# A fused tokenizer, retention and expert kernel: the second norm behind the masks, `near` and state in a new order, decays local to a chunk, and more row work on ScalarE

## The chip, the cores and the metric

The kernel runs on one core of one Trainium2 chip. Its engines are TensorE (matrix products, PE in the rows), VectorE (DVE), ScalarE (ACT), GpSimd (POOL) and SyncE (SP), which only issues transfers; each works through its own list of instructions in order, and semaphores tie them together. The metric is the device time of one execution, in microseconds (us). Less is better.

## The reference

For 32 images: 196 patches of 16x16x3 pixels are embedded in 256 numbers (with a bias and a position), and 128 rows of text are appended, so S = 324 tokens of D = 256. Then a retention layer, and then experts:

```
h   = concat(embed(x) + be + pos, txt)
z   = layernorm(h)
q, k, v = z per head (8 heads of 32) times Wq, Wk, Wv
ret = ((q k^T) * D) v,  D[n, m] = gamma_head ** (n - m) for n >= m, else 0
ret = normalise(ret, per head) * gn_w + gn_b
g   = z @ W1;   h2 = h + (g * sigmoid(g) + ret) @ W2
y   = layernorm(h2)
p   = softmax(y @ gate^T over 8 experts); each expert takes its 81 best tokens of an image
out = h2, plus p * (gelu(y[taken] @ w1) @ w2) added to the tokens taken
```

All is float32. The kernel makes many products out of float16 halves (a high and a low part), which is why operands such as `xT`, `xhl` and `wr` have two parts.

## The kernel before

**Three chunks.** The 324 tokens of an image are laid out as chunks of 98, 98 and 128 rows (`CH`). Retention is computed by chunk: inside a chunk as masked scores (`sc`) times `xh`, and from earlier chunks through a state (`sbd`) that is multiplied with `qT`. The decays are folded into operands: `qT` is the projection times `dq` = gamma^n, `kT` is the normed input times `dk` = gamma^-n, `kt` (by GpSimd) times `kd`, all with n counted over the whole image, and `mask` is then only zeros and ones.

**Steps of an image.** `attention(i, p)` has one body per engine for each step p of image i. Step 0 embeds (bank 0 of `pa`); 1 turns the normed input `xh` into `xT` (high half by ScalarE, L1009; low half by VectorE, L1224) and `kT` (L1226); 2 projects q; 3 computes the gate, its tanh on ScalarE (`th`, which shares a tile with `oT`, L1019) and `s2` = (th + 1) g on VectorE (L1236); 4 computes the state into bank 0 (L735, it waits for `s2`, which reads that bank) and `sbd`; 5 and 6 are the scores and their masks (L745, L1209); 7 is the retention product, its copy `rT` and three column copies that prepare the next image's pixels (`take_left`, L1000 to 1002); 8 multiplies by Wv, squares (ScalarE, L1027), sums (VectorE, L1264) and normalises into `rn` (L1270); 9 turns `rn` and makes `oT` = rn * gn + `s2b` (L1279), where `s2b` is `s2` with weight and shift, made by GpSimd (L1529); 10 multiplies by W2, to which the folded gate is appended. `post(i)` adds the residual into `h2`, takes `far`, the gate's part that comes through W2 (from bank 3), and measures the rows. `norm2(i)` (`second_norm`) finds the inverse root in nine small dependent operations, writes the logits `lg` = (far) * rs2 and the normed rows `xs` (L1135). Step 11 copies the high half of `xs` on ScalarE (L1034, "hi copy"), subtracts the low half on GpSimd (L1534) and stores both by SP. Step 12 is `near` of the NEXT image: the gate's part that comes from the normed input (TensorE L800, VectorE L1287 to 1292). The scores wait for it, as both use bank 3.

**Order.** `attention_steps()` writes the order out by hand, and each step has a gap (`GAP`) in which expert work is put. For image i it is: 5, 6, 7 of i; 8 of i; 0 of i+1; 9 of i; norm1 of i+1; 10 of i; 1 and 2 of i+1; `post` of i; 3 of i+1; `norm2` of i; 4 of i+1; 11 of i; 12 of i (`near` of i+1). All engines walk through the same list. Before the experts begin, `WARM` puts products in that only keep TensorE's clock up.

**Groups.** Images form groups of 2, 4, 4, 4, 4, 4, 4, 4, 2 (`SIZES`). After a group's last image `softmax` takes its logits; the choice of the 81 best runs as 11 rounds of three VectorE instructions (`choose`, L1364 to 1367) spread over the first two images of the next group, then `pack` (L1377) holds the choice, TensorE turns it (`turn_index`, L868) and `idx` (L1390) lets GpSimd fetch rows. `plan()` spreads the 8 experts of a group over the gaps of the following four images, in proportion to the gaps; a window opens (`opens`) at step 7 or 12 of a group's second image.

**Experts.** For expert e TensorE runs 8 column blocks of the first product (L902, six instructions each, banks 0 and 1 of `pf` in turn), ScalarE makes Gelu (L1041) and the high half (L1049), VectorE the low half (L1418, "split"), and TensorE the second product (L924), which waits for no Gelu any more. Block m of the first product waits for the Gelu of block m-2, and a Gelu for the split of the pair of blocks two before, since `h1f` holds two pairs. ScalarE's Gelus stand in its one list between the steps of the images, so whatever ScalarE waits for there holds them up.

## Time and profile before

| | us |
|---|---|
| median of 3 runs (lowest, highest) | 1917.38 (1915.35, 1919.94) |
| profiled execution, its own time | 1916.5 |
| its span from first to last instruction | 1913.4 |
| TensorE busy | 1657.8 (87%) |
| VectorE busy | 1333.6 (70%) |
| ScalarE busy | 786.9 (41%) |
| GpSimd busy | 766.2 (40%) |
| mean granted clock of TensorE | 0.957 of full speed |

Busy times come from the profile of one execution. The time of the execution is 3.1 us more than the span. Where a row says `<-` behind an idle time, it names what the engine waited for last. Line numbers (L902) are those of the kernel before.

### The profile page before, as it was taken

The page shows a single profiled execution, that of the slowest core. Times are in us where ns is not written, and L with a number is a line of the kernel's source. Part 1 is how long each engine was busy: PE and PEld are TensorE (multiplying, and loading weights), DVE is VectorE, ACT ScalarE, POOL GpSimd, SP SyncE. Part 2 cuts the span into 40 slices and gives each one's busy share as a digit, 9 for nine tenths or more (in the row PEclk, how much of TensorE's full clock was granted, in tenths as well). Part 3 has the DMA queues.
Part 4 walks back from the last instruction along what each step waited for, and adds up shares of the span by engine and source line. Part 5 has one row for each costly group of instructions (what it writes and reads, how often), then busy time and mean ns, then how long its engine had stood idle before and what let it go on. Part 6 is the DMA issues. An engine that isn't in the chain of part 4 may idle for free. (4 is left out here: it accounts for less than half of the span.)

```text
span 1913.4 us, 38597 instructions
## 1 busy us (share of the span) xinstructions
PE 1657.8 (87%) x15178; PEld 1284.4 (67%) x15178; DVE 1333.6 (70%) x3507; ACT 786.9 (41%) x1486; POOL 766.2 (40%) x598
## 2 busy tenths in 40 slices
PE   3876777668998899899998999989988999799887
PEld 2544666557776677677776777667767777566676
DVE  3778787896688777966687668866796567654332
ACT  0221343433443344434443444344444445255464
POOL 0100322125442464335432554246533553365364
PEclk9988888889999999999999999999999999899999
DMA  9975588648876798768874887589876875356575
GB/s 130 199 151 96 84 194 201 138 139 170 172 172 150 147 195 171 165 112 181 178 173 100 182 182 174 141 158 188 183 150 129 175 160 158 97 166 176 146 235 148
DMA packets 215469, 304.64 MB, mean 159 GB/s; under 512 B 60642, under 2 KB 189882, under 8 KB 196858
## 3 DMA queue, kind: packets, MB, share of 16 engines
q1 hardware_dynamic: 139186, 123.86, 37.7%
q10 hardware_dynamic: 20552, 135.65, 21.2%
q0 software_dynamic: 55552, 42.68, 14.1%
q8 instruction: 120, 1.97, 0.4%
q14 instruction: 59, 0.48, 0.1%
HBM read 242.52 MB, written 59.41 MB: 158 GB/s over the span
## 5 line engine op out<-in xcount | busy, mean ns | idle before, releaser
L902 PE MATMUL pf<-xin,wr 128*128 128x324 f16 (+1 forms) x3456 | 486.3, 289 | 66.4 <-ACT h1f L1041 61.2
L1574 POOL DMA_INDIRECT out_dram<-y,slout x200 | 354.9, 1775 | 414.9 <-ACT y L1069 266.8
L924 PE MATMUL pf<-h,wr 128*128 128x324 f16 (+1 forms) x3456 | 464.5, 292 | 0.0
L902 PEld LDWEIGHTS pf<-xin,wr 128*128 128x128 f16 x3456 | 311.7, 98 | 197.9 <-issue 58.4
L924 PEld LDWEIGHTS pf<-h,wr 128*128 128x128 f16 x3456 | 320.4, 100 | 112.7 <-issue 0.3
L1559 POOL DMA_INDIRECT xg<-x_split,idx x256 | 276.7, 1081 | 259.1 <-DVE idx L1390 170.9
L1041 ACT ACTIVATE h1f<-pf,wsc 128x324 f32<-128x324 f32 (+1 forms) x576 | 277.1, 497 | 236.0 <-PE pf L902 174.7
L1418 DVE SCALAR_TENSOR_TENSOR h<-h1f,wsc,h 128x648 f16<-128x648 f32 (+1 forms) x288 | 250.3, 879 | 150.6 <-ACT h L1049 148.0
L1058 ACT COPY yT<-pf 128x324 f32<-128x324 f32 (+1 forms) x144 | 56.9, 398 | 367.5 <-PE pf L924 367.5
L661 PE MATMUL pa<-we,xt 128*98 128x256 f32 x768 | 176.2, 387 | 0.0
L1049 ACT ACTIVATE h<-h1f,wsc 128x648 f16<-128x648 f32 (+1 forms) x216 | 167.4, 775 | 7.0
L661 PEld LDWEIGHTS pa<-we,xt 128*98 128x98 f32 x768 | 166.3, 245 | 2.4
L1209 DVE TENSOR_TENSOR sc<-pa,cst 98x784 f32<-98x784 f32 (+1 forms) x96 | 98.4, 1053 | 49.4 <-PE pa L745 49.4
L1069 ACT ACTIVATE y<-pf,gs 128x256 f32<-128x256 f32 (+1 forms) x200 | 79.1, 462 | 97.8 <-PE pf L935 97.8
L1264 DVE TENSOR_REDUCE ss<-sq 128x16 f32<-128x512 f32 x64 | 32.3, 546 | 121.9 <-ACT sq L1027 121.3
L1529 POOL TENSOR_SCALAR s<-s,undo,gn 128x324 f32<-128x324 f32 x64 | 43.7, 764 | 179.8 <-DVE s L1236 172.3
L785 PE MATMUL pa<-w2g,oT 128*128 128x264 f32 (+2 forms) x512 | 97.8, 346 | 14.9 <-DVE oT L1279 14.9
L1543 POOL TENSOR_TENSOR kt<-xh,cst 98x512 f32<-98x512 f32 x32 | 44.5, 1392 | 138.1 <-DVE xh L1135 115.6
L745 PE MATMUL pa<-qT,kT 32*98 32x98 f32 (+1 forms) x1536 | 60.2, 292 | 42.5 <-DVE near L1292 41.6
L785 PEld LDWEIGHTS pa<-w2g,oT 128*128 128x128 f32 x512 | 78.8, 198 | 24.6 <-DVE oT L1279 17.4
L745 PEld LDWEIGHTS pa<-qT,kT 32*98 32x98 f32 (+1 forms) x1536 | 48.5, 191 | 59.3 <-issue 53.5
L1534 POOL TENSOR_TENSOR xhl<-xs,xhl 128x768 f16<-128x768 f32 x32 | 66.8, 2086 | 42.7 <-ACT xhl L1034 32.8
(165 smaller groups left out, 2159.0 us busy)
## 6 DMA issues: line engine op xcount, KB each, us to landing
wr<-w_split ACTq DMA_DIRECT2D x128, 1024.0 KB, 6.6
xt<-in_x_dram SPq DMA_DIRECT2D x160, 196.0 KB
xt<-in_x_dram SPq DMA_DIRECT2D x96, 189.0 KB
w_split<-wr SPq DMA_DIRECT2D x16, 1024.0 KB, 5.0
raw<-in_L_ffn_w_dram SPq DMA_DIRECT2D x24, 512.0 KB, 8.6
xe<-in_x_dram SPq DMA_DIRECT2D x32, 196.0 KB
out_dram<-h SPq DMA_DIRECT2D x32, 196.0 KB
x_split<-xhl SPq DMA_DIRECT2D x32, 196.0 KB
```

Source lines behind the costliest of these rows:

```text
L661: last = pe.matmul(pa[0:HP, 0, D * c:D * (c + 1)], patches(xt, j, c), we[:, j, :], start=j == 0, stop=j == ES - 1)
L745: last = pe.matmul(pa[0:n, r, o:o + n], kT[a, hf, t0:t0 + n], qT[a, hf, t0:t0 + n], start=True, stop=True)
L785: last = pe.matmul(pa[:, bank, o:o + d1 - d0], oT[:, hf, t0:t0 + P], w2g[:, hf, d0:d1], start=hf == 0, stop=hf == DH - 1)
L902: last = pe.matmul(pf[:, m % 2, 0:n], wr[:, e % 2, 0, wp, o:o + P], xin[:, e % 2, hf, xp, 0:n], start=k == 0, stop=k == 5)
L924: last = pe.matmul(pf[:, 2 + dh, 0:n], wr[:, e % 2, 1, wp, o:o + P], hidden(e)[:, hp, f, :], start=k == 0, stop=k == 3 * FO - 1)
L1041: act.activation(h1f[:, m // 2 % 2, m % 2, 0:n], pf[:, m % 2, 0:n], ACT.Gelu, scale=wsc[:, e % NE, 0:1])\
L1049: act.activation(hidden(e)[:, 0, f - 1:f + 1, :], h1f[:, m // 2 % 2, :, 0:n], ACT.Copy, scale=wsc[:, e % NE, 1:2]).then_inc(c_hh, 1)
L1069: act.activation(y[0:n, e % 2, c, :], pf[0:n, bank, o:o + D], ACT.Copy, scale=gs[0:n, group_of(e) % 2, e % NE, c:c + 1]).then_inc(c_y, 1)
L1209: return dve.tensor_tensor(dst, src, m, ALU.mult)
L1418: dve.scalar_tensor_tensor(hidden(e)[:, 1, f - 1:f + 1, :], pair, scale, hi, ALU.mult, ALU.subtract)\
L1559: pool.indirect_dma_start(out=xg[0:CAP, e % 2, s, :], out_offset=None, in_=scr_x[g % 3][0:SIZES[g] * S], in_offset=bass.IndirectOffsetOnAx ...
L1574: pool.indirect_dma_start(out=out_rows, out_offset=bass.IndirectOffsetOnAxis(ap=slout[0:n, g % 2, e % NE, c:c + 1], axis=0), in_=y[0:n, e ...
```

## The change

1. **Order.** `norm2` and step 11 of image i-1 now stand behind the masks of image i, ahead of its step 8, if image i isn't the first of its group; for a group's last image they stand right behind step 4 of the next. Step 12 is gone: `near` is made in step 4, ahead of the state. Its gap and that of step 11 are now one gap of 3 behind step 4, and three clock-keeping products per image at the beginning are gone.
2. **State.** It goes to bank 2 of `pa` and no longer waits for `s2`; the scores wait for `s2` instead.
3. **Decays.** n is counted inside a chunk. `mask` becomes one of 128 columns per head, which holds gamma^-m as well; `kT` is a plain copy, made by ScalarE behind `xT`, and VectorE makes the low half of `xT` out of `kT`, no longer out of PSUM. The second state is the first times gamma^98 (`full`) plus the new one: two instructions in place of one.
4. **ScalarE.** It also makes `s2b` (2 instructions, in step 5) and the normed rows `xs` (3 instructions, in step 11, from `rs2` and the new `nb2` = -mean * rs2 of VectorE).
5. **Small things.** W1 and W2 are loaded by SP's queue rather than ScalarE's; `project_q` takes the low half of `xT` last and waits for it only then; `small` and `mean_of` share the tile `sc`; several waits follow the new order.

The diff, cut to its core (`pe`, `act`, `dve` and `pool` are the lists of TensorE, ScalarE, VectorE and GpSimd):

```diff
-GAP = {1: 1, 2: 5, 3: 3, 4: 4, 5: 3, 6: 5, 7: 4, 8: 3, 9: 5, 10: 3, 11: 1, 12: 2}
-WARM = {1: 3, 2: 10, 3: 4, 4: 7, 6: 7, 7: 5, 8: 3, 10: 9, 12: 3}
+GAP = {1: 1, 2: 5, 3: 3, 4: 4, 5: 3, 6: 5, 7: 4, 8: 3, 9: 5, 10: 3, 11: 3}
+WARM = {1: 3, 2: 10, 3: 4, 4: 7, 6: 7, 7: 5, 8: 3, 10: 9}
...
         choose(i, "mask")
+        if s:
+            put(0, ("norm2", i - 1))
+            put(0, ("attn", i - 1, 11))
         put(GAP[8], ("attn", i, 8), i, 8)
...
             put(GAP[3], ("attn", i + 1, 3))
-        put(0, ("norm2", i), i, "norm2")
+        choose(i, "norm2")
         if more:
             put(GAP[4], ("attn", i + 1, 4), i, 4)
         elif g:
             choose(i, 4)
-        put(GAP[11], ("attn", i, 11))
+        if i + 1 == FIRST[g + 1]:
+            put(0, ("norm2", i))
+            put(0, ("attn", i, 11))
+        put(GAP[11], ("gap", i))
         if g and s == 0 and not calm(g - 1):
             put(0, ("index", g - 1))
-        put(GAP[12], ("attn", i, 12))
...
-    return step[2] == (12 if calm(GROUP[step[1]][0] - 1) else 7)
+    g, s = GROUP[step[1]]
+    return (s, step[2]) == ((2, 4) if calm(g - 1) else (1, 7))
...
                 def project_q(i):
-                    pe.wait_ge(c_xT, i + 1)
                     pe.wait_ge(c_k, i + 1)
...
                 def state(i):
                     pe.wait_ge(c_kt, i + 1)
-                    pe.wait_ge(c_s2, i + 1)
+                    if i:
+                        pe.wait_ge(c_far, i)
...
                     elif p == 4:
+                        route_near(i)
                         state(i)
-                        if i == 0:
-                            route_near(0)
                     elif p == 5:
                         pe.wait_ge(c_state, 2 * i + 1)
+                        pe.wait_ge(c_s2, i + 1)
                         pe.wait_ge(c_near, i + 1)
+                        g, s = GROUP[i]
+                        if g and s == 1 and not calm(g - 1):
+                            pe.wait_ge(c_idx, g)
...
                         act.activation(xT[:, 0, :, :], pa[:, 0:2, 0:S], ACT.Copy, scale=XS).then_inc(c_xThi, 1)
+                        act.copy(kT[:, :, :], pa[:, 0:2, 0:S]).then_inc(c_k, 1)
...
+                    elif p == 5:
+                        act.wait_ge(c_s2, i + 1)
+                        for hf in range(DH):
+                            last = act.activation(s2b[:, hf, :], s2[:, hf, :], ACT.Identity,
+                                                  bias=gn[:, 1, hf:hf + 1], scale=unw)
+                        last.then_inc(c_s2b, 1)
...
                     elif p == 11:
+                        act.wait_ge(c_nb2, i + 1)
+                        if i:
+                            act.wait_ge(c_lo, i)
+                        for c in range(3):
+                            last = act.activation(xs[:, c, :], h2[:, i % 2, c, :], ACT.Identity, bias=nb2[:, c:c + 1],
+                                                  scale=rs2[:, c:c + 1])
+                        last.then_inc(c_xs, 1)
                         act.wait_ge(c_xs, i + 1)
...
-                    m = mask[0:n, 0:n].unsqueeze(1).unsqueeze(1).broadcast_to([n, HPH, 2, n])
+                    m = mask[0:n, :, 0:n].rearrange("p (h r) n -> p r h n", h=2)
...
                         dve.wait_ge(c_xThi, i + 1)
-                        dve.scalar_tensor_tensor(xT[:, 1, :, :], pa[:, 0:2, 0:S], XS, xT[:, 0, :, :],
+                        dve.wait_ge(c_k, i + 1)
+                        dve.scalar_tensor_tensor(xT[:, 1, :, :], kT[:, :, :], XS, xT[:, 0, :, :],
                                                  ALU.mult, ALU.subtract).then_inc(c_xT, 1)
-                        dve.tensor_tensor(kT[:, :, :], pa[:, 0:2, 0:S], dk, ALU.mult).then_inc(c_k, 1)
...
                     elif p == 4:
+                        take_near(i)
                         dve.wait_ge(M_ST, i + 1)
...
-                        dve.tensor_tensor(sbd[:, :, 1, :], sbd[:, :, 1, :], sbd[:, :, 0, :], ALU.add)\
-                            .then_inc(c_state, 1)
+                        for hf in range(DH):
+                            last = dve.scalar_tensor_tensor(sbd[:, hf, 1, :], sbd[:, hf, 0, :], full[:, hf:hf + 1],
+                                                            sbd[:, hf, 1, :], ALU.mult, ALU.add)
+                        last.then_inc(c_state, 1)
...
                 def second_norm(i):
                     dve.wait_ge(c_mv2, i + 1)
+                    if i:
+                        dve.wait_ge(c_xs, i)
...
-                    if i:
-                        dve.wait_ge(c_hi, i)
-                        dve.wait_ge(c_lo, i)
-                    normalise(h2[:, i % 2, :, :], mv2, rs2, xs, c_xs)
+                    dve.scalar_tensor_tensor(nb2[:, :], mv2[:, :, 0], -1.0, rs2[:, :], ALU.mult, ALU.mult)\
+                        .then_inc(c_nb2, 1)
...
-                    elif p == 3:
-                        pool.wait_ge(c_s2, i + 1)
-                        if i == 0:
-                            pool.wait_ge(c_ready, 1)
-                        for hf in range(DH):
-                            last = pool.tensor_scalar(s2b[:, hf, :], s2[:, hf, :], unw, gn[:, 1, hf:hf + 1],
-                                                      ALU.mult, ALU.add)
-                        last.then_inc(c_s2b, 1)
```

## Rows read from the trace of the kernel before

**Rows 1.** Busy time by stretch, whole kernel: stretch, length, busy and instructions per engine, clock.

```profile
300.00:400.00 100.00, 67.88 (x641) 58.10 (x639) 86.81 (x225) 39.23 (x73) 24.55 (x19) 0.86 0.76 168
...
1100.00:1200.00 100.00, 96.54 (x904) 75.40 (x902) 75.33 (x197) 46.58 (x85) 51.87 (x39) 1.00 0.84 175
```

**Rows 2.** What TensorE waited for, whole span: total us, times, longest.

```profile
PE pf L902 <- ACT h1f L1041: 61.2, 63, 7.4
...
PE pa L745 <- DVE near L1292: 41.6, 14, 5.1
...
PE pa L868 <- DVE pack L1377: 28.6, 9, 7.5
...
PE pa L735 <- DVE s L1236: 13.4, 13, 2.9
```

**Rows 3.** Groups of instructions: busy us, mean ns of one, idle before.

```profile
L1226 DVE TENSOR_TENSOR kT<-pa,cst 128x648 f32<-128x648 f32 x32 | 26.3, 821 | 0.0
...
L1135 DVE TENSOR_SCALAR xs<-h,mv,rs 128x256 f32<-128x256 f32 x96 | 34.5, 415 | 0.3
...
L1022 ACT COPY rT<-pa 128x648 f32<-128x648 f32 x32 | 22.3, 698 | 103.0 <-PE pa L760 102.9
...
L1154 DVE SCALAR_TENSOR_TENSOR wv<-h1f,vsum,cst 128x128 f32<-128x128 f32 x2 | 0.6, 349 | 0.0
...
L1058 ACT COPY yT<-pf 128x324 f32<-128x324 f32 (+1 forms) x144 | 56.9, 398 | 367.5 <-PE pf L924 367.5
...
L1069 ACT ACTIVATE y<-pf,gs 128x256 f32<-128x256 f32 x128 | 53.6, 462 | 97.8 <-PE pf L935 97.8
```

**Rows 4.** End of image 14, first of its group: DVE, then PE, in order of time.

```profile
800.00 0.15 DVE L1113 TENSOR_SCALAR va<-mv 128x3 f32<-128x3 f32 x1
...
806.36 3.10 DVE L1292 TENSOR_TENSOR near<-near,std 128x24 f32<-128x24 f32 x1
...
809.61 1.36 PE L745 MATMUL pa<-qT,kT 32*98 32x98 f32 x32 [2.81 <-DVE near L1292]
```

**Rows 5.** Image 15, second of its group: ACT, DVE and PE.

```profile
823.97 0.52 ACT L1002 COPY xt<-xe 32x392 f32<-32x392 f32 x1
...
826.85 1.01 DVE L1264 TENSOR_REDUCE ss<-sq 128x16 f32<-128x512 f32 x2 [4.12 <-ACT sq L1027]
...
832.84 0.26 PE L868 MATMUL pa<-cst,pack 32*81 32x32 f32 x1 [2.18 <-DVE pack L1377]
```

**Rows 6.** Image 16, third of its group: DVE and PE.

```profile
881.43 1.01 DVE L1264 TENSOR_REDUCE ss<-sq 128x16 f32<-128x512 f32 x2 [7.05 <-ACT sq L1027]
...
887.43 0.86 DVE L1418 SCALAR_TENSOR_TENSOR h<-h1f,wsc,h 128x648 f16<-128x648 f32 x1
...
889.82 1.82 PE L902 MATMUL pf<-xin,wr 128*128 128x324 f16 x12
```

**Rows 7.** End of image 13, last of its group: PE and ACT.

```profile
748.04 0.99 PE L902 MATMUL pf<-xin,wr 128*128 128x324 f16 x6
...
751.72 0.99 PE L902 MATMUL pf<-xin,wr 128*128 128x324 f16 x6
...
753.48 1.82 PE L902 MATMUL pf<-xin,wr 128*128 128x324 f16 x12 [0.77 <-ACT h1f L1041]
...
752.10 0.81 ACT L1034 CAST xhl<-xs 128x768 f16<-128x768 f32 x1
```

**Rows 8.** Stretches behind two waits of TensorE; the granted clock is third from the end.

```profile
809.60:816.00 6.40, 6.39 (x72) 4.75 (x72) 4.70 (x7) 0.00 (x0) 0.00 (x0) 0.73 0.28 67
...
832.80:839.00 6.20, 6.16 (x34) 4.18 (x35) 1.98 (x7) 3.09 (x6) 0.00 (x0) 0.72 0.50 52
```

**Rows 9.** The first 450 us: waits from 190 to 450, then two instructions.

```profile
PE pa L745 <- DVE near L1292: 16.7, 5, 5.1
...
34.92 0.69 DVE L1217 TENSOR_TENSOR h<-pa,posb 98x512 f32<-98x512 f32 x1 [3.23 <-issue]
...
188.44 0.31 PE L868 MATMUL pa<-cst,pack 16*81 16x16 f32 x1 [7.47 <-DVE pack L1377]
```

More of the change, by code:

```diff
@@ L83 @@
 C_DQ = 0
-C_DK = C_DQ + DH * S
-C_KD = C_DK + DH * S
-C_MASK = C_KD + 2 * HEADS
-C_BD = C_MASK + P
+C_MASK = C_DQ + DH * S
+C_KD = C_MASK + HEADS * P
+C_FULL = C_KD + HEADS
+C_BD = C_FULL + DH
 C_ID = C_BD + P
@@ L418, in build @@
         rs2 = sb("rs2", [P, 3])
+        nb2 = sb("nb2", [P, 3])
         xs = sb("xs", [P, 3, D])
@@ L520, in build @@
             sem("c_" + n) for n in ("scA", "scB", "sq", "ss", "rg", "rn", "oT", "h2"))
-        c_st2, c_mv2, c_rs2, c_xs, c_hi, c_lo, c_std, c_near, c_far, c_lg = (
-            sem("c_" + n) for n in ("st2", "mv2", "rs2", "xs", "hi", "lo", "std", "near", "far", "lg"))
+        c_st2, c_mv2, c_rs2, c_nb2, c_xs, c_hi, c_lo, c_std, c_near, c_far, c_lg = (
+            sem("c_" + n) for n in ("st2", "mv2", "rs2", "nb2", "xs", "hi", "lo", "std", "near", "far", "lg"))
         c_soft, c_exp, c_prob, m_pT, c_val, c_top, c_pick, m_iT, c_idx = (
@@ L597, in _ @@
                 load_text(0)
+                for m in range(DH):
+                    sp.dma_start(aw32[:, RG + m, :, :], W1.rearrange("(h p) d -> p h d", h=DH)[:, :, P * m:P * (m + 1)])\
+                        .then_inc(d_mats, 16)
+                for hf in range(DH):
+                    sp.dma_start(w2g[:, hf, 0:D], W2[P * hf:P * (hf + 1), :]).then_inc(d_mats, 16)
                 sp.dma_start(posb[0:HP, :, :], pos[0].rearrange("(c p) d -> p c d", c=2)).then_inc(d_pos, 16)
@@ L713, in project_q @@
                         pe.wait_ge(c_ready, 1)
-                    for hf in range(DH):
-                        for n, (wp, xp) in enumerate(PASSES):
+                    for n, (wp, xp) in enumerate(PASSES):
+                        if xp:
+                            pe.wait_ge(c_xT, i + 1)
+                        for hf in range(DH):
                             last = pe.matmul(pa[:, hf, 0:S], aw[:, wp, AQ, hf, :], xT[:, xp, hf, :],
-                                             start=n == 0, stop=n == 2)
+                                             start=n == 0, stop=n == 2, skip_group_check=True)
                     last.then_inc(M_Q, 1)
@@ L848, in attention @@
                         mix(i)
-                    elif p == 12 and i + 1 < B:
-                        route_near(i + 1)
                 def turn_choice(g):
@@ L988, in load_attention_weights @@
                             act.dma_start(aw32[a, k, :, a], w.rearrange("(h r) d e -> r d h e", h=DH)[r]).then_inc(d_weights, 16)
-                    for m in range(DH):
-                        act.dma_start(aw32[:, RG + m, :, :], W1.rearrange("(h p) d -> p h d", h=DH)[:, :, P * m:P * (m + 1)])\
-                            .then_inc(d_mats, 16)
-                    for hf in range(DH):
-                        act.dma_start(w2g[:, hf, 0:D], W2[P * hf:P * (hf + 1), :]).then_inc(d_mats, 16)
                 def take_left(i):
@@ L1019, in attention @@
                         act.activation(th[:, :, :], pa[:, 0:2, 0:S], ACT.Tanh, scale=unth).then_inc(c_th, 1)
+                    elif p == 5:
+                        act.wait_ge(c_s2, i + 1)
+                        for hf in range(DH):
+                            last = act.activation(s2b[:, hf, :], s2[:, hf, :], ACT.Identity,
+                                                  bias=gn[:, 1, hf:hf + 1], scale=unw)
+                        last.then_inc(c_s2b, 1)
                     elif p == 7:
@@ L1281, in attention @@
                         last.then_inc(c_oT, 1)
-                    elif p == 12 and i + 1 < B:
-                        take_near(i + 1)
                 def take_near(i):
@@ L1523, in attention @@
                         pool.partition_all_reduce(aamr[:, :], aam[:, :], P, RADD_MAX).then_inc(c_aamr, 1)
-                    elif p == 3:
-                        pool.wait_ge(c_s2, i + 1)
-                        if i == 0:
-                            pool.wait_ge(c_ready, 1)
-                        for hf in range(DH):
-                            last = pool.tensor_scalar(s2b[:, hf, :], s2[:, hf, :], unw, gn[:, 1, hf:hf + 1],
-                                                      ALU.mult, ALU.add)
-                        last.then_inc(c_s2b, 1)
                     elif p == 11:
@@ L1612, in constants @@
     t = np.zeros((P, C_ALL), np.float32)
-    n, p = np.arange(S), np.arange(P)
+    p = np.arange(P)
+    n = np.concatenate([np.arange(k) for _, k in CH])
     for hf in range(DH):
@@ L1616, in constants @@
         t[:, C_DQ + S * hf:C_DQ + S * (hf + 1)] = per_row[:, None] ** n
-        t[:, C_DK + S * hf:C_DK + S * (hf + 1)] = per_row[:, None] ** -n.astype(np.float64)
-    for c in range(2):
-        t[0:HP, C_KD + HEADS * c:C_KD + HEADS * (c + 1)] = gamma[None] ** -(HP * c + np.arange(HP, dtype=np.float64))[:, None]
-    t[:, C_MASK:C_BD] = p[None] >= p[:, None]
+        t[:, C_FULL + hf] = per_row ** HP
+    for head in range(HEADS):
+        t[:, C_MASK + P * head:C_MASK + P * (head + 1)] = (p[None] >= p[:, None]) * gamma[head] ** -p[:, None].astype(np.float64)
+    t[0:HP, C_KD:C_FULL] = gamma[None] ** (HP - np.arange(HP))[:, None]
     t[:, C_BD:C_ID] = p[None] // HD == p[:, None] // HD
```

30 lines of the change are left out of this document (15 added, 15 removed).

## The prediction, made before the change was run

> **What bounds the kernel now.** I read the busy time by stretch first, then TensorE's waits, then the costliest groups, then the order of time for one group of four images. The 20 stretches show two regimes. From 450 to 1600 us they look like the second row, TensorE busy 96.5 of 100 us and VectorE 75; from 100 to 450 us like the first, TensorE at 68 and VectorE at 87 [rows 1]. So the middle is bound by TensorE, and only what makes TensorE wait counts; the beginning is bound by chains through VectorE. TensorE's waits name four places that the change touches: first expert products behind the Gelu of ScalarE, 61.2 us; scores behind `near`, 41.6; the turning of the indices behind `pack`, 28.6; the state behind `s2`, 13.4 [rows 2]. The middle repeats every 193 us or so, a group, so I work out one group and multiply.
>
> **What moves off VectorE.** The keys' multiplication, 0.82 us, and the three row operations of the second norm, 34.5 us over 32 images, so 1.08 each [rows 3]. Added are `nb2` (a tiny operation; the first of the norm took 0.15 [rows 4]) and two products of 128x128 instead of one sum: the nearest row has 349 ns each, so 0.1 to 0.3 more [rows 3]. VectorE loses 1.5 to 1.8 us per image. ScalarE gains: a copy like `rT`, 0.70; two rows for `s2b` and three for `xs`. For a row with a per-partition scale the nearest is 462 ns at 256 columns [rows 3], and the three overlap, so I take 1.4 us for `xs` (lower bound 1.08, VectorE's own; upper 1.7, if the second pointer costs a fifth more) and 1.1 for `s2b`. ScalarE's load goes from 41% to about 46%: its total does not matter, its order does. The key copy follows `xT` and `s2b` the scores of chunks 0 and 1; both are followed by second expert products, ahead of whose `yT` copies ScalarE idles 367.5 us, 5.1 for each of 72 experts [rows 3]. So both cost nothing. If that cover were gone each would hold the Gelus behind it by its own length. GpSimd loses `s2b`, which nobody waits for.
>
> The Trainium skill (ScalarE: Activation LUTs, What ACT_TABLE_LOAD costs) puts a further pointer operand at about 93 ns. By it the three rows take about 1.6 us instead of 1.4, and my sum would rise by some 4 us.
>
> **End of an image, first of a group (image 14).** VectorE runs without a gap; its second norm lies from 800.0 to 803.3 ahead of `sbd` and `near`, and TensorE's scores wait 2.81 us for `near` until 809.61 [rows 4]. With the norm gone, `near` before the state, and the state no longer behind `s2` (0.7 us of wait), `near` and `sbd` are done near 802.7 and the scores find all at 805.3. Gain 2.81, 0.7 (a short one of the 13 waits for `s2`), and 0.8 for the hi copy that leaves this place (the 63 waits for a Gelu are 1 us each on average [rows 2]): 4.3. Behind the wait the granted clock is 0.73 for 6.4 us [rows 8], part of the time at 1.2 GHz: 0.27 x 6.4 = 1.7 more. Gain 6.0. Its own norm comes one image later.
>
> **Second of a group (image 15).** The norm of image 14 (2.1 us: nine steps of 0.2 with their gaps, `lg`, `nb2`) now follows three selection rounds and ends near 824.9, in VectorE's idle 4.12 us. ScalarE is free at 824.5, when its third column copy ends [rows 5]. It then does `xs` 1.4 and the hi copy 0.81 [rows 7] ahead of two Gelus and the squares: everything through squares, sums, `rn`, last round and `pack` is 2.7 late. TensorE already waits 2.18 for `pack` [rows 5] and will wait 4.9. At this image's end a stall of 1.1 behind the hi copy goes. Net +1.6; the clock is down there already (0.72 [rows 8]).
>
> **Third (image 16).** The norm lies in an idle 7.05 us, but ScalarE's 2.15 us delay the squares; the sums start at 883.6 instead of 881.43, and the split at 887.43 moves to 889.6. The Gelu that needs its buffer then ends at 891.0, and TensorE's product of 889.82 [rows 6] starts 1.2 later. Against it goes the 0.77 stall behind the hi copy. Net +0.45.
>
> **Last (image 13).** The same +1.2 in its middle. At its end the norm may not be put off, as the softmax needs it, and it now stands behind the state. TensorE ends `near` and state at 750.2; `sbd` and the two products last to 751.7, the norm to 753.8, `xs` and the copy to 756.0. All this time ScalarE stands at the head of its queue with the Gelu of the products of 749.8 behind it, which before ran at 750.8. TensorE can do two blocks, to 751.8, and must wait for that Gelu, until 756.7: 4.9 us, where the block of 751.72 had no wait, and only 0.77 before the next [rows 7]. With the clock at the same price 1.8 more: +1.2 + 4.9 - 0.8 + 1.8 = 7.1. Late next are the scores of image 14, by as much.
>
> **Sum of the middle.** Five firsts -30, six seconds +10, six thirds +3, six lasts +42: +25. Near the end, image 30 gains its norm and keys on a VectorE that is the chain, -4.
>
> **The first 450 us.** Of the 41.6 us of waits for `near` 16.7 lie from 190 to 450 us, and TensorE waits 7.47 for the first `pack` [rows 9]. Taking 3.3 us of norm and 0.75 of keys out of VectorE's chain gains, for images 0 to 6: 3.6, 1.7, 4.5, 4.5, 4.0, 1.0, 4.0 = 23.3 (3.3 + 0.75 where VectorE is the chain, up to 0.5 more where the state waited for `s2`; 1.7 and 1.0 at images 1 and 5, the last of their groups, where only `near` and the keys get out of the way and the norm stays). The middle of images 1, 3, 4 and 5 gives back 3.3, 2.7, 1.5 and 3.6: ScalarE's `xs` and copy, 2.2, stand before the squares, and reductions and splits leave VectorE no gap, so that up to 2.1 of norm come on top: 11.1. Net -12, and 3 for the clock: -15. The three clock-keeping products that go lie inside waits: nothing. W1 and W2 move to SP's queue ahead of position, bias and decays, and the second load of constants grows by 188 KB; what waits on these has 3.23 us of VectorE's idle as cover [rows 9]. Gone, it would cost the excess once, 1 to 2 us. SP's wait for the halves now stands ahead of the next image's loads, but these have an image's length.
>
> **Total.** +25 - 4 - 15 = +6. The profiled execution took 1916.5 us, 3.1 over its span and 0.9 under the median of the runs, so 1922.5 in its own time and 1923 as a median. A kernel within 0.2%, 3.8 us, can't be told from no change.
>
> **Rivals.** (1) The start gives back nothing: if reductions and splits leave the norm of images 1 to 5 an idle slot and the squares are not late, the start gains 23 plus the clock of 5 stalls, about 30, not 15. Then 1917 + 25 - 4 - 30 = 1908. It decides from 21 us of gain on. For it speaks that VectorE is at 87% there [rows 1]; against, that TensorE waits there for `oT` too, behind the squares. (2) VectorE is slowed by GpSimd. `near` took 3.10 us instead of 0.2 in image 14 [rows 4]; now `xT`'s second half reads two tensors of SBUF, and GpSimd's 2.1 us subtraction falls beside the sums. Were the chain to `rn` 1.5 us later in 12 thirds and lasts, 18 us: 1941. The Trainium skill (GPSIMD Engine Reference, Key points) says that GpSimd shares its SBUF interfaces with VectorE and contends with VectorE instructions of two SBUF inputs; by that rule the slow `near` agrees. (3) It doesn't do what it says in time: ScalarE's new work hides everywhere, also at a group's end, because VectorE is earlier than I count, while the start's gains are lost in its ends: 1917.
>
> **Chances.** Forecast 0.40, (1) 0.30, (2) 0.13, (3) 0.17. The forecast's own range is 1917 to 1931: group's end 3 to 6 us, and the unknown rows. The range for 8 in 10 reaches over (1) and most of (2): 1903 to 1938. Faster by over 0.2%: nearly all of (1) and a little of (3) and the forecast, 0.34; within: 0.20; slower 0.46.
>
> **What would show it.** Right: scores no longer wait for `near`, the state not for `s2`; waits for the Gelu of 4 to 5 us once in four images, just behind the state; the wait for `pack` near 4.9 in the middle; the gap of VectorE before the sums shorter. Wrong: ScalarE's `xs` ends before 753 in an image like 13, or the rows take under 1 us; or the stretches from 100 to 450 us shrink by over 20.

## The result: 6.1% slower, and where the time went

The changed kernel took 2035.6 us (median of 4 runs, 2032.7 to 2036.2) against 1917.8 of the kernel before beside it: a ratio of 1.061 (95% interval 1.059 to 1.063), 118 us more. Forecast were 6 more, with a range up to 21. The lean to slower was right, the size was not, and most of what made it slower was in no term. One execution of run 10 below fell into a slower state of the chip (3230 us) and is left out of its time.

The long stretch from 450 to 1700 us, first of the changed kernel, then of the kernel before (columns as in [rows 1]):

```profile
450.00:1700.00 1250.00, 1114.21 (x9765) 854.97 (x9766) 763.37 (x2123) 569.10 (x1050) 476.45 (x355) 0.93 0.73 149
```

```profile
450.00:1700.00 1250.00, 1165.11 (x10686) 901.59 (x10687) 907.58 (x2378) 548.49 (x1014) 572.29 (x439) 0.98 0.75 161
```

In the same 1250 us TensorE did 9765 instructions instead of 10686. Per instruction it was busy 114.1 ns (1114.21 / 9765) where it had been 109.0, and idle 13.9 ns where it had been 7.9. For 10686 instructions that is 54 us of slower running and 64 us of standing still. Almost half of the loss is not in any wait: it is the clock, 0.93 granted instead of 0.98, in stretches behind waits. The whole kernel shows the same: TensorE was busy 1709.8 us with 15169 instructions, after 1657.8 us with 15178.

TensorE's waits over the whole span, changed kernel (us in total, times, longest):

```profile
PE pf L918 <- ACT h1f L1066: 80.1, 49, 8.2
PE pf L898 <- ACT h1f L1066: 56.3, 54, 3.5
PE pa L884 <- DVE pack L1403: 42.4, 8, 8.1
PE pa L870 <- DVE prob L1372: 23.5, 5, 4.7
```

`near` and `s2` of [rows 2] are gone, as intended. First products behind a Gelu rose from 61.2 to 80.1, `pack` from 28.6 to 42.4. Two are new in this size: the transposes of gathered rows (L898) behind a Gelu, and `turnp`'s products (L870) behind `prob`, five times 4.7.

The groups that answer to [rows 3], changed kernel (busy us, mean ns of one, idle before):

```profile
L1053 ACT ACTIVATE xs<-h,nb,rs 128x256 f32<-128x256 f32 x96 | 50.6, 590 | 55.6 <-DVE nb L1351 55.3
...
L1035 ACT ACTIVATE s<-s,gn,undo 128x324 f32<-128x324 f32 x64 | 38.2, 643 | 5.2 <-DVE s L1261 5.2
...
L1021 ACT COPY kT<-pa 128x648 f32<-128x648 f32 x32 | 22.2, 693 | 0.0
...
L1273 DVE SCALAR_TENSOR_TENSOR sbd<-sbd,cst 128x128 f32<-128x128 f32 x64 | 19.6, 349 | 1.1
...
L1317 DVE TENSOR_TENSOR near<-near,std 128x24 f32<-128x24 f32 x32 | 6.2, 193 | 1.1
...
L1083 ACT COPY yT<-pf 128x324 f32<-128x324 f32 (+1 forms) x144 | 57.0, 399 | 283.9 <-PE pf L940 283.9
```

None of these explains 118 us: ScalarE gained 104 us of work (890.9 busy, 786.9 before; forecast 3.2 an image, 102) and still has 283.9 us of idle ahead of its `yT` copies.

**What the order shows.** The planner writes one list. Between step 4 of image 14 and `turnp` of group 3 it holds this; fE.k is block k of the first product of expert E, gE one half of its gather transposes, sE a quarter of its second product, and 14.5 is step 5 of image 14:

```
before: 14.4 f19.5 13.11 f19.6 13.12 soft f19.7 f20.0 f20.1 EXP 14.5 PROB g21 g21 s19 s19 14.6 s19 s19 14.7 TURNP
after:  14.4 norm2 13.11 f19.7 f20.0 f20.1 soft g21 g21 s19 14.5 s19 s19 14.6 s19 f20.2 f20.3 14.7 EXP PROB TURNP
before: ... f18.4 to f18.7 13.9 norm1 f19.0 f19.1 g20 13.10
after:  ... f18.6 f18.7 f19.0 f19.1 g20 13.9 norm1 g20 s18 13.10
```

`opens` moved from step 12 to step 4 for the six windows in the middle (`calm` marks their groups), so each of these begins three units of gap earlier, and all of its blocks stand elsewhere against the image. `exp` is put behind the next f.1 after `soft`; that f.1 now comes ahead of `soft`, so `exp`, `prob` and `turnp` stand in a row. The end of image 13 in the changed kernel, TensorE, then ScalarE and VectorE (start, length, engine, idle before):

```profile
766.50 0.70 PE L898 MATMUL pf<-ident,xg 81*128 81x81 f16 x8 [3.54 <-ACT h1f L1066]
...
789.04 1.82 PE L918 MATMUL pf<-xin,wr 128*128 128x324 f16 x12
796.34 1.80 PE L918 MATMUL pf<-xin,wr 128*128 128x324 f16 x6 [5.48 <-ACT h1f L1066]
...
816.62 0.72 PE L870 MATMUL pa<-cst,prob 98*32 98x98 f32 x3 [4.69 <-DVE prob L1372]
```

```profile
793.41 1.58 ACT L1053 ACTIVATE xs<-h,nb,rs 128x256 f32<-128x256 f32 x3 [4.46 <-DVE nb L1351]
...
814.08 1.28 ACT L1111 ACT_TABLE_LOAD   x1
815.38 0.28 ACT L1111 ACTIVATE lexp<-ldif 128x96 f32<-128x96 f32 x1
```

```profile
815.69 0.32 DVE L1367 TENSOR_REDUCE lsum<-lexp 128x12 f32<-128x96 f32 x1 [8.03 <-ACT lexp L1111]
```

The wait of 5.48 is the one that was forecast as 4.9: ScalarE stands at `xs` for `nb` with the Gelu behind it. The other two were not: the exponential comes only after `rT`, three column copies and a table load, and TensorE waits 4.69 for it; and the gather transposes wait 3.54 for a Gelu in the middle of the image. That Gelu is late because VectorE is: with ScalarE idle for 3.99 us, it waits for a split, which stands on VectorE behind the sums, `rn` and the next image's rows, and the sums had waited 7.72 us for the squares, which stand on ScalarE behind `xs` and the hi copy:

```profile
758.52 1.01 DVE L1291 TENSOR_REDUCE ss<-sq 128x16 f32<-128x512 f32 x2 [7.72 <-ACT sq L1045]
...
764.87 0.86 DVE L1442 SCALAR_TENSOR_TENSOR h<-h1f,wsc,h 128x648 f16<-128x648 f32 x1
```

```profile
765.82 0.95 ACT L1066 ACTIVATE h1f<-pf,wsc 128x324 f32<-128x324 f32 x2 [3.99 <-DVE h L1442]
```

The forecast had this path, in the third and the last image, at 1.2 us, with the blocks of before behind it. Behind each of the three waits the clock is low:

```profile
766.50:772.00 5.50, 5.50 (x35) 4.13 (x36) 4.63 (x16) 1.11 (x2) 0.00 (x0) 0.50 1.04 234
796.30:802.20 5.90, 5.79 (x66) 3.98 (x66) 4.70 (x7) 2.87 (x5) 3.36 (x3) 0.69 0.60 219
816.60:822.40 5.80, 5.78 (x34) 4.62 (x34) 4.81 (x16) 3.68 (x7) 1.96 (x2) 0.67 0.04 4
```

At 0.50, all at 1.2 GHz, twelve instructions of a second product take 3.44 us (at 768.66) instead of 1.81 (at 774.97).

The second image of the group (image 15) answers to [rows 5]; VectorE, then TensorE:

```profile
854.23 0.18 DVE L1317 TENSOR_TENSOR near<-near,std 128x24 f32<-128x24 f32 x1
...
877.09 1.01 DVE L1291 TENSOR_REDUCE ss<-sq 128x16 f32<-128x512 f32 x2 [4.99 <-ACT sq L1045]
```

```profile
883.38 0.34 PE L884 MATMUL pa<-cst,pack 32*81 32x32 f32 x1 [5.39 <-DVE pack L1403]
```

`near` takes 0.18 us and nobody waits for it [rows 4]; VectorE waits 4.99 for the squares where it had waited 4.12, and TensorE waits 5.39 for `pack` where it had waited 2.18. The forecast had 4.9.

### The profile page after: what moved, and what is told of

The parts are those of the page before. It is cut to its first block and busy times, and to the rows that moved or that the text cites. A ratio compares the mean times of both kernels' runs of the same rounds, so it can differ in the third digit from the quotient of the medians.

```text
span 2034.0 us, 38673 instructions
## 1 busy us (share of the span) xinstructions
PE 1709.8 (84%) x15169; PEld 1312.5 (65%) x15169; DVE 1247.8 (61%) x3443; ACT 890.9 (44%) x1678; POOL 712.6 (35%) x534
## 5 line engine op out<-in xcount | busy, mean ns | idle before, releaser
L918 PE MATMUL pf<-xin,wr 128*128 128x324 f16 (+1 forms) x3456 | 501.7, 296 | 88.0 <-ACT h1f L1066 80.1
L940 PE MATMUL pf<-h,wr 128*128 128x324 f16 (+1 forms) x3456 | 482.1, 297 | 0.0
L918 PEld LDWEIGHTS pf<-xin,wr 128*128 128x128 f16 x3456 | 320.1, 100 | 231.9 <-ACT h1f L1066 80.2
L1442 DVE SCALAR_TENSOR_TENSOR h<-h1f,wsc,h 128x648 f16<-128x648 f32 (+1 forms) x288 | 236.8, 824 | 171.3 <-ACT h L1074 167.9
L1083 ACT COPY yT<-pf 128x324 f32<-128x324 f32 (+1 forms) x144 | 57.0, 399 | 283.9 <-PE pf L940 283.9
L1550 POOL TENSOR_TENSOR xhl<-xs,xhl 128x768 f16<-128x768 f32 x32 | 52.5, 1641 | 316.0 <-ACT xhl L1059 301.5
L1559 POOL TENSOR_TENSOR kt<-xh,cst 98x512 f32<-98x512 f32 x32 | 35.8, 1120 | 286.6 <-DVE xh L1160 272.7
L898 PE MATMUL pf<-ident,xg 81*128 81x81 f16 x1024 | 68.4, 218 | 64.9 <-ACT h1f L1066 56.3
L1020 ACT ACTIVATE xT<-pa 128x648 f16<-128x648 f32 x32 | 22.7, 708 | 205.0 <-PE pa L680 204.8
L898 PEld LDWEIGHTS pf<-ident,xg 81*128 81x128 f16 x1024 | 54.8, 109 | 85.1 <-issue 57.8
L1250 DVE SCALAR_TENSOR_TENSOR xT<-kT,xT 128x648 f16<-128x648 f32 x32 | 26.6, 832 | 106.0 <-ACT kT L1021 106.0
```

The costliest lines, as they stand in the source:

```text
L898: last = pe.transpose(turned[:, hf, part, s, 0:CAP], xg[0:CAP, e % 2, s, o:o + P], ident16[0:CAP, 0:CAP])
L918: last = pe.matmul(pf[:, m % 2, 0:n], wr[:, e % 2, 0, wp, o:o + P], xin[:, e % 2, hf, xp, 0:n], start=k == 0, stop=k == 5)
L940: last = pe.matmul(pf[:, 2 + dh, 0:n], wr[:, e % 2, 1, wp, o:o + P], hidden(e)[:, hp, f, :], start=k == 0, stop=k == 3 * FO - 1)
L1083: last = act.copy(yT[:, dh, 0:n], pf[:, 2 + dh, 0:n])
L1442: dve.scalar_tensor_tensor(hidden(e)[:, 1, f - 1:f + 1, :], pair, scale, hi, ALU.mult, ALU.subtract)\
```

## The experiments

The kernel before was measured anew beside each set of runs, so kernels are compared by their ratio to it; "+21 us" is the ratio less 1, times 1917. Kernel 7 is the kernel of run 7, and so on. The stretch from one image's embedding to the next gives the place of a loss within a group (us, median of the groups between images 10 and 29), beside how much later than before the embedding of image 10 began. A column is named by the image whose end the stretch holds: "last" runs from the embedding of a group's first image to that of its second, since step 9 and all behind it of the last image before come after that embedding.

| kernel | ratio | us | at image 10 | last | first | second | third |
|---|---|---|---|---|---|---|---|
| before | 1 | 0 | 0 | 48.9 | 55.5 | 54.6 | 48.3 |
| changed | 1.061 | +117 | +9.8 | 68.1 | 50.2 | 56.4 | 54.1 |
| 1 old places | 1.011 | +21 | -10.5 | 55.9 | 49.6 | 56.9 | 50.6 |
| 7 last norm ahead of step 4, rows on VectorE | 0.991 | -18 | -20.6 | 53.5 | 49.6 | 56.8 | 49.1 |
| 9 a third of the shift back | 1.020 | +38 | -5.1 | 57.6 | 49.4 | 58.2 | 49.8 |
| 11 norms in their old place | 0.989 | -21 | -10.2 | 49.0 | 54.9 | 54.7 | 48.7 |
| 14 first norm alone put off | 0.986 | -26 | -20.0 | 49.0 | 49.6 | 58.7 | 48.7 |
| 15 three neighbours mended | 1.029 | +55 | +0.3 | 59.2 | 51.4 | 55.7 | 52.0 |

**1. The changed kernel with the expert work where it was.**

```diff
-    if step[0] != "attn" or GROUP[step[1]][0] == 0:
+    if step[0] not in ("attn", "gap") or GROUP[step[1]][0] == 0:
...
-    return (s, step[2]) == ((2, 4) if calm(g - 1) else (1, 7))
+    return s == 1 and step[0:1] + step[2:] == (("gap",) if calm(g - 1) else ("attn", 7))
```

> The changed kernel with one edit in the planner: the window of expert work opens behind the gap after step 11's old place instead of at step 4, so that the expert products and gathers stand against the images' steps where they stood in the kernel before (by three units of the planner later than in the changed kernel). Theory A, the placement is the cause: the change put the ten blocks of a group 3 units earlier against the image, exp, prob and turnp came to stand back to back and the gathers directly behind blocks whose Gelus are held up; with the old places it should take back 75 to 100 of the 118 us, 1935 to 1960 us, near what the blind sum gave. Theory B, the placement is harmless and the norms behind masks and the group's end (rows waiting for nb2 on ScalarE) are the cause: 2015 to 2035 us. Theory C, the 108 us of new work on ScalarE are the cause wherever the blocks stand: 2015 to 2035 us too.

1937.7 us, ratio 1.0112 (1.0081 to 1.0144). Theory A holds; the place at which a window opens gives back 96 of 117 us. Its waits from 450 to 1700 us:

```profile
PE pf L918 <- ACT h1f L1066: 69.3, 41, 4.6
PE pa L884 <- DVE pack L1403: 26.2, 6, 4.7
PE pf L898 <- ACT h1f L1066: 6.2, 10, 3.3
```

No wait for `prob`, and the gather transposes wait 6.2 us (46.9 in the changed kernel in this stretch).

**2. The kernel before with the expert work where the change put it.** The reverse edit of `opens`, nothing else.

> The kernel before with the expert work placed as in the changed kernel (the window opens at step 4 of the group's third image) and nothing else of the change. Theory A: 60 to 100 us slower than before, 1975 to 2020 us, with exp, prob and turnp back to back and a new wait of TensorE of 3 to 5 us for prob once in each group of four. Theories B and C: 1912 to 1925 us, since no operation has changed.

2013.8 us, 1.0501 (1.0475 to 1.0527), +96 us without one changed operation. The same two waits appear, in the same stretch:

```profile
PE pf L903 <- ACT h1f L1042: 47.0, 18, 4.1
PE pf L883 <- ACT h1f L1042: 30.2, 29, 2.5
PE pa L857 <- DVE prob L1347: 23.5, 5, 4.7
PE pa L869 <- DVE pack L1378: 13.1, 5, 2.6
```

Runs 1 and 2 agree on 96 us from both sides. Theories B and C fall as the main cause.

**3. Exponentials early in the changed kernel.**

```diff
-        elif owed is not None and not ready and step[0] == "mm1" and step[2] == 1:
+        elif owed is not None and not ready and (step[0] == "mm1" and step[2] == 1
+                                                 or step[0] == "mm2" and step[2:] == (0, 0)):
```

> The changed kernel, expert work where the change put it, but the exponentials of the group's softmax stand behind the first second-product block after soft and prob behind step 5, instead of both right ahead of turnp. If the wait for prob (23.5 us in five waits) and what is late behind the exponentials on ScalarE are a large part of the loss, 1995 to 2015 us; if that is one symptom and the Gelus and gathers lose the rest alone, 2015 to 2030 us; if the placement does not matter, 2030 to 2040 us.

2006.0 us, 1.0470 (1.0442 to 1.0498): 27 us by ratio. The 23.5 us of wait for `prob` are gone with the slow clock behind them; the gathers' waits for a Gelu rose from 46.9 to 54.5 us.

**4. Kernel 1 with a group's last norm ahead of step 4.**

```diff
         choose(i, "norm2")
+        if i + 1 == FIRST[g + 1]:
+            put(0, ("norm2", i))
+            put(0, ("attn", i, 11))
         if more:
             put(GAP[4], ("attn", i + 1, 4), i, 4)
...
-        if i + 1 == FIRST[g + 1]:
-            put(0, ("norm2", i))
-            put(0, ("attn", i, 11))
```

> The kernel of the first run (old places of the expert work) with the second norm of a group's last image, and its step 11, ahead of step 4 of the next image instead of behind near and state. The blind forecast priced that order at 7.1 us in each of six groups (4.9 of a wait of TensorE for Gelus behind the state's and the norm's vector work and the rows on ScalarE, 1.8 of clock): by it 25 to 42 us less than the first run. Rival: the rows have to pass ScalarE before the softmax either way, so the wait only moves, within 8 us of the first run.

1931.5 us, 1.0068 (1.0039 to 1.0096), 6 us under kernel 1 beside it by the medians and 8 by ratio, with intervals that overlap. The rival holds: Gelu waits are 66.0 us in 43 after 69.3 in 41, and the stretch "last" is no shorter (56.8 after 55.9). That the norm stands behind the state is not what makes that wait long. The wait at the end of image 13 in kernels 1, 4, 7 and 11:

```profile
755.27 5.04 PE L918 MATMUL pf<-xin,wr 128*128 128x324 f16 x18 [4.62 <-ACT h1f L1066]
747.94 1.80 PE L918 MATMUL pf<-xin,wr 128*128 128x324 f16 x6 [4.29 <-ACT h1f L1066]
734.79 1.23 PE L918 MATMUL pf<-xin,wr 128*128 128x324 f16 x6 [3.58 <-ACT h1f L1059]
745.62 1.82 PE L914 MATMUL pf<-xin,wr 128*128 128x324 f16 x12 [1.07 <-ACT h1f L1055]
```

In the first three, step 11 stands right behind `norm2` in the list, so ScalarE stands idle at it until the norm is through, with a Gelu behind; in kernel 7, with the rows on VectorE, for 3.73 us:

```profile
733.47 0.83 ACT L1052 CAST xhl<-xs 128x768 f16<-128x768 f32 x1 [3.73 <-DVE xs L1153]
```

In kernel 11, as before the change, step 4 and four first-product blocks (f19.2 to f19.5) stand between the two, and the wait is 1.07.

**5. Exponentials late in the kernel before.** The condition that run 3 widened is made one that never holds, so `exp` and `prob` both stand at `turnp`.

> The kernel before, its expert work where it is, with one edit: the exponentials of the group's softmax and its probabilities both stand right ahead of turnp, as in the changed kernel, instead of exp behind a first-product block ahead of step 5 and prob behind step 5. If the late exponentials alone cost what taking them forward gave back in the third run (29.6 us), 1942 to 1952 us, with the wait of TensorE for prob; if they cost only where the Gelus are held up as well, 1917 to 1930 us; if they are most of the placement's price after all, 1975 us or more.

1943.5 us, 1.0138 (1.0095 to 1.0181), +26 us, with

```profile
PE pa L856 <- DVE prob L1346: 28.2, 6, 4.7
```

The same 27 us from the other side, within the interval.

**6. Step 5 ahead of the gathers.** A pass over the finished list moves `("attn", i, 5)` in front of gathers and a first second-product block.

> The changed kernel, with one edit in the order: step 5 (scores of chunks 0 and 1, masks, gate sum) ahead of the two gathers and the first second-product block that stood in front of it, so that it is TensorE's cover between first products 0 and 1 of an expert and the gather transposes that wait for their Gelus. exp and prob stay late. Gathers behind Gelus without cover are the second part of the placement's loss (waits of the gather transposes 46.9 us from 450 to 1700 us, 10.5 before): by that theory 30 to 60 us less than the changed kernel, 1975 to 2005 us, and the waits of the gathers fall under 25 us. Rival: the waits move to the next block that needs a Gelu, and the loss lies in where the image's chain falls: 2025 to 2040 us.

2024.2 us, 1.0549 (1.0510 to 1.0587): 12 us, just below the rival's range. The gather waits went from 46.9 us in 33 to 44.0 in 23 only, so mostly the rival holds: there are fewer of them, but longer ones.

**7. Kernel 4 with the normed rows on VectorE.**

```diff
-                        for c in range(3):
-                            last = act.activation(xs[:, c, :], h2[:, i % 2, c, :], ACT.Identity, bias=nb2[:, c:c + 1],
-                                                  scale=rs2[:, c:c + 1])
...
+                    normalise(h2[:, i % 2, :, :], mv2, rs2, xs, c_xs)
```

> The fourth kernel (old places, last norm ahead of near and state; 1931.5 us) with the normed rows computed on VectorE again, 1.08 us a time there instead of 1.58 on ScalarE, where the hi copy follows as before. If the rows on ScalarE are what lengthens the waits for Gelus and pack (66.0 and 24.8 us from 450 to 1700 us against 38.7 and 15.2 before), 1905 to 1920 us; if the hi copy's and the key copy's place is the cause, within 4 us of the fourth kernel; if VectorE is short of the 1.08 us in the first 450 us, the middle's gain and the start's loss offset each other and the time is 1925 to 1935 us with the images 0 to 7 10 us longer.

1900.7 us, 0.9908 (0.9871 to 0.9944): 31 us less by ratio, and faster than the kernel before. Its waits from 450 to 1700 us:

```profile
PE pf L918 <- ACT h1f L1059: 50.0, 37, 3.6
PE pa L884 <- DVE pack L1398: 22.5, 6, 4.0
PE pf L898 <- ACT h1f L1059: 5.3, 12, 1.8
```

ScalarE spends 1.58 us on what costs VectorE 1.07 (34.1 us over 32 images here), and it spends them ahead of Gelus that TensorE wants. Of the 31 us the profiles put 7 ahead of image 10 (-20.6 after -13.4); in the stretch "last" 3.3 go (53.5 after 56.8).

**8. Kernel 4 with the gate sum's weight and shift on GpSimd.** The two ScalarE instructions of step 5 go back to GpSimd's step 3.

> The fourth kernel with the gate sum's weight and shift on GpSimd again instead of ScalarE (1.29 us a time there). The blind forecast costed the move at nothing because the second expert products cover it: then within 3 us of the fourth kernel, 1928 to 1935 us. Rival: it stands ahead of the Gelus or score copies that TensorE waits for, 0.5 us and more in each image: 1905 to 1922 us. Other side: GpSimd's two operations slow VectorE's masks and are waited for by oT: over 1937 us.

1936.1 us, 1.0087 (1.0058 to 1.0116) beside 1.0068: no difference beyond the intervals, though 1 us above the range expected. Within the intervals that move was free, as forecast.

**9. The window opens one unit of three behind step 4.**

```diff
-        put(GAP[11], ("gap", i))
+        put(1, ("gap", i))
+        put(GAP[11] - 1, ("rest_of_gap", i))
```

on kernel 1.

> The changed kernel with the window of expert work opening one of the three units behind step 4 (the change: none, the kernel before and the first run: all three). The exponentials come to stand behind a first-product block by themselves, as in the third run. If the price grows evenly with the shift, two thirds of 98 us stay, about 2003 us. If it is made of single neighbours (exponentials, first products four and more in a row ahead of gathers while VectorE is at the sums of step 9), it is the third run's 2006 us or more, since the late exponentials are gone and the rest is still there: 2000 to 2030 us. If only the exponentials and step 5's place counted, 1950 to 1975 us.

1958.7 us, 1.0199 (1.0181 to 1.0218). A third of the shift gives back 79 of 96 us. The price does not grow evenly, so it matters which blocks come to stand beside which step; the number is that of the third case, though its reasons (exponentials and step 5) are too few, as runs 3 and 6 show.

**10. The changed kernel with the normed rows on VectorE.** The edit of run 7, on the changed kernel.

> The changed kernel, its expert work where the change put it, with the normed rows on VectorE again, as in the seventh run, which took 31 us from the fourth. If the two causes add, 2035.6 - 31 = 2000 to 2010 us; if the shifted places are so full of waits already that the rows hide in them, 2020 to 2036 us; if the rows on ScalarE are what makes the shifted places dear (the Gelus held up by them), 1960 to 1985 us.

1984.8 us, 1.0344 (1.0322 to 1.0366): 51 us less, where the same edit was worth 31 with the old places. That is just inside the third case: rows and shifted places together cost some 20 us more than apart, give or take about 10. (The 31 were taken from kernel 4, whose last norm stands ahead of step 4; here it stands behind.) From 450 to 1700 us the gathers' waits for a Gelu fell from 46.9 us, the longest 3.5, to

```profile
PE pf L898 <- ACT h1f L1059: 30.4, 34, 1.9
```

That fits the path seen at image 13, where the rows delay the squares, these the sums, and the sums the split that the Gelu waits for; the path was not shown apart from other Gelus that both hold up.

**11. Kernel 7 with all norms in their old place.**

> The seventh kernel (old places of the expert work, rows on VectorE; 1900.7 us), its second norm ahead of step 4 and step 11 behind it for every image, as in the kernel before, near and state still moved, keys and gate sum still on ScalarE. It shows what the norm behind the masks is worth: the blind terms have 3 us of norm leaving VectorE's chain in each first of a group and much of the start's 15 us: 1915 to 1930 us. Rival: near ahead of the state and the shorter keys bring it all and the norm's place nothing: 1898 to 1905 us.

1899.0 us, 0.9888 (0.9871 to 0.9904), the rival. The putting off brings the first of a group 5.3 us and costs the last 4.5 and the second 2.1 (table): in the middle it loses, and kernel 7 makes up for that ahead of image 10, where it is 10.4 us earlier (-20.6 and -10.2), so nothing is left in the sum. The 4.5 at the last need not come from the putting off: there step 11 went back behind step 4 as well (run 4). And kernel 11 keeps a cost that the kernel before had in `near`: beside GpSimd's subtraction its pair of `sbd` products takes 3.4 to 3.5 us at the end of five groups' first image, 1.9 to 2.4 in five more places, and 0.61 elsewhere.

```profile
L1262 DVE SCALAR_TENSOR_TENSOR sbd<-sbd,cst 128x128 f32<-128x128 f32 x64 | 42.0, 697 | 1.1
```

In kernel 7 the same products take 22.3 us. Kernels 7 and 11 are faster than the kernel before by what is left of the change: `near` ahead of a state in a bank of its own, decays inside a chunk, keys and gate sum on ScalarE, and the small things. These were not taken apart further.

**12 and 13. Step 9 ahead of the gather, without and with early exponentials.** A pass over the changed kernel's list moves a first gather that stands directly ahead of step 9 behind `norm1`.

> The changed kernel with one edit in the order: wherever the first gather of an expert stood directly ahead of step 9 (twice in each four images), it stands behind it, so that the turning of the sums lies between first product 1 and the gather transposes that wait for its Gelu, as in the ninth kernel. Exponentials stay late. If this neighbour is the unnamed part, 30 to 45 us less than the changed kernel, 1990 to 2006 us, and the longest wait of a gather falls from 3.5 to about 1.4 us. Rival: the wait moves to another Gelu, as in the sixth run: 2020 to 2036 us.

> The same with the exponentials early, as in the third run. If the two neighbours are what the ninth kernel mended, 1955 to 1975 us; if the twelfth kernel gains nothing, 1995 to 2010 us, and the rest is the even shift of all blocks.

2013.8 us, 1.0523 (1.0499 to 1.0547): 17 us, between the two cases; the longest gather wait fell from 3.5 to 2.8, not to 1.4. With early exponentials 1991.3 us, 1.0400 (1.0380 to 1.0420): 41 us, in neither of the two cases, and near the sum of runs 3 and 12 (27 + 17).

**14. Kernel 11, only the first image's norm put off.**

> The eleventh kernel (1899.0 us: norms in their old place, near and state moved, keys and gate sum on ScalarE, rows on VectorE), with the norm behind the next image's masks for the first image of each group alone. In the seventh kernel, which put off all norms, the end of the first image was 5.3 us shorter than in the eleventh, the next 2 longer, the third 1, the last 4. If these belong to the norm of that very image, 3 us less in each of eight groups, 1875 to 1885 us. Rival: the gain of the first image's end comes from the neighbours' norms too and goes when they return: 1895 to 1903 us.

1887.1 us, 0.9862 (0.9835 to 0.9888), the best kernel seen, though its interval touches that of kernel 11. Not as expected: 5.3 us less at the first, 4.0 more at the second. Most of what its profile gains beyond kernel 11's lies ahead of image 10, where the two stand at -20.0 and -10.2, and where VectorE is the fuller engine.

**15. All three orders mended in the changed kernel** (runs 3, 6 and 12).

> The changed kernel with all three orders mended: exponentials early, gathers behind step 9, step 5 ahead of the gathers. If they add, a little under the thirteenth run, 1975 to 1985 us, and 40 us of the placement stay with the shift of all blocks; if they share a cause, no less than the thirteenth run, 1987 to 1995 us; if together they free what each alone only moved, 1945 to 1965 us, the ninth run's level.

1982.1 us, 1.0289 (1.0247 to 1.0332): 62 us back, 27 + 12 + 17 = 56 were to be expected if they add. They do, within the intervals. The 34 us from here to kernel 1 have no neighbour of their own name. A third of them lies ahead of image 10 (+0.3 and -10.5), and in the middle the last has most (59.2 and 55.9); which of the blocks makes them stays open.

## Why the prediction was wrong, step by step

**The step that failed** is the one that turned one group into a sum: "The middle repeats every 193 us or so, a group, so I work out one group and multiply". Each image was worked out with its expert blocks where the trace of before has them ("both are followed by second expert products"). The change's own first item merges two gaps and moves the opening of the windows, so they were elsewhere. That item is in the change and was never costed. Price: 96 us (runs 1 and 2), which no rival contained. The lean to slower was borne out by 21 us of what had been costed and by 96 of what had not; that it fits the result is in good part luck. No stretch of the profile before shows the new places; they come out of running `plan()` on both lists, which needs no chip.

**With the places kept, the terms can be read from kernel 1.** Forecast first, then kernel 1 less before (table):

| term | forecast | kernel 1 |
|---|---|---|
| last of a group | +7.1 | +7.0 |
| first | -6.0 | -5.9 |
| second | +1.6 | +2.3 |
| third | +0.45 | +2.3 |
| the start, to image 10 | -15 | -10.5 |
| images 10 to 29 | +25 | +31.7 |
| after that | -4 | +2.2 |
| sum | +6 | +23.4 |

The mechanisms stand: `near` and `s2` no longer waited for, a new wait at the group's end, `pack` late in the second image (4.9 forecast, 5.39 in the changed kernel, 4.75 in kernel 1). At image 9 the start's gain was still 12.2. The last row is the difference of the profiled spans; +23.4 is over the forecast's own range of 14 and just beyond the whole range of 21; by the ratio of run 1, which is 21 us and uncertain by 6, it lies at that range's edge. The undersized terms are the third image, the start and the end. For the start the forecast took its fullest row, VectorE at 87%, for all of 100 to 450 us; over that stretch it was busy 288.34 of 350 us, 82%, and TensorE 71%, not 68.

**The group's end was right in size and wrong in cause.** The wait came as forecast, 4.62 in kernel 1 for 4.9, with ScalarE standing at step 11 and the Gelu behind it. But the forecast laid it to the norm standing behind the state, and undoing that order gives 6 to 8 us (run 4), not 25 or more. The rows on ScalarE are not most of it either: with them on VectorE 3.58 of the wait stay, and the 31 us of run 7 are spread over the kernel. What goes with the wait is step 11 standing directly behind `norm2`, without expert work between: where there is some, in kernel 11, 1.07 is left and the stretch is as long as before (49.0 and 48.9). Kernel 11 also puts the third image's norm back, and no run separates the two.

**`xs` at 1.4 us was too short.** It takes 1.58, inside the bounds of 1.08 and 1.7. By the figures of the Trainium skill (ScalarE: Activation LUTs, What ACT_TABLE_LOAD costs), 186 ns and 0.833 ns a column, and about 93 ns for each pointer operand, the estimate for one such row is 585 ns, and 642 for 324 columns; the trace agrees, with 590 and 643. With 1.6 us for the three rows the sum would have been some 4 us nearer. `s2b` (1.19 an image) and `kT` (0.69) were as forecast, and that `s2b` costs nothing held in run 8. The same for `kT` was not tried alone.

**Rivals.** (1) The start gives back nothing: no; in the changed kernel image 10 was 9.8 us later, in kernel 1 10.5 earlier, and only kernels 7 and 14 reach 20. (2) VectorE slowed by GpSimd: no; `near`, whose 3.10 us spoke for it, went from 642 to 193 ns on average, the sums took 684 and 408 ns as before, `xT`'s second half 832 after 825, and GpSimd's own subtraction fell from 2086 to 1641. (3) Everything hides: no; 1.061.

## What to carry to other kernels

When a change touches the list from which a planner places work, even by merging two gaps, write the placed list of both kernels side by side before costing anything else; here that alone decided 96 of 117 us. Work moved to a less busy engine costs what it holds up in that engine's list: 1.58 us an image on an engine idle more than half the time cost 31 us. A step that waits for another engine wants work between itself and what it waits for: put back to back, norm and step 11 made TensorE wait 3.6 to 5.5 us at the end of image 13. And in a kernel bound by TensorE, add to each wait the slower clock behind it, here almost as much again.

## What the runs showed of the hardware

- The 5.5 to 5.9 us behind three waits of 3.5 to 5.5 us ran at a mean granted clock of 0.50 to 0.69; over 1250 us TensorE was 5.1 ns slower per instruction, which is 54 of 118 us.
- A VectorE operation with two inputs in SBUF is held up beside GpSimd's subtraction of 128x768. In the kernel before, `near` has (least, median and most ns)

```profile
L1292 DVE TENSOR_TENSOR near<-near,std x32: 182/183/3111, 54.3 to 1667.2; 128x24 f32<-128x24 f32 x32
```

  The five of over 3 us are those that ran while the subtraction did; their mean of 0.64 is those five and 27 of about 0.18. In kernel 11 `near` is away from the subtraction and takes 0.18, and the `sbd` products that now stand beside it take up to 3.5 instead of 0.61. The subtraction itself took 2073 ns in kernel 11, where it follows the norm in its old place, and 1665 in kernel 7, where it stands behind the masks. The Trainium skill (GPSIMD Engine Reference, Key points) has the two engines share their SBUF interfaces, with contention for VectorE instructions of two SBUF inputs; these numbers fit it, though no run here varied VectorE's operands alone.
- Reading `xT`'s source from SBUF instead of PSUM changed nothing for VectorE: 832 ns after 825.
